# Constant products on TensorE during its waits, and rearranged chains around the experts

### What does this kernel compute?

```python
L0: SAGE mean aggregation          ; causal attention (4 heads, 2 KV heads, rotary) + SwiGLU experts, top 2 of 8
L1: relational messages + one LSTM cell + MLP ; GELU experts, top 2 of 8
L2: graph attention, 8 heads       ; dense GELU experts, top 2 of 8 weights
L3: U-net of 3 pooling levels (top half by score, k = 313, 157, 79) ; hidden layer + top 1 of 8 experts
def _layernorm(x, axis=-1, eps=1e-05):
    m = jnp.mean(x, axis=axis, keepdims=True)
    v = jnp.var(x, axis=axis, keepdims=True)
    return (x - m) / jnp.sqrt(v + eps)
def _rmsnorm(v, w):
    return v * jax.lax.rsqrt(jnp.mean(v * v, axis=-1, keepdims=True) + EPS_RMS) * w
```

### What does the change do?

`stay_busy(bank, times)` multiplies the identity by itself `times` times, 128 columns each, into a PSUM bank that the following work overwrites. It is called with fixed counts at about thirty places ahead of waits of TensorE (some 460 products in one execution). The layer and RMS normalization ahead of the attention are computed from one set of statistics, and so are the two layer normalizations ahead of layer 1's experts (`own_norm` is dropped). The router of layer 1 gives its logits with tokens on the partitions, and its bias is loaded as a row by a new DMA. The ranking uses three element operations in place of four, and the mixing weights are computed behind the row lists. ScalarE runs one small `Exp` ahead of four stages. In layer 3 the places come after all five transposes of hidden rows. Cut to its core:

```diff
+            def load_table(func):
+                act.activation(probe, CONST(const, "ones", 1)[:, 0:1], func)
+            def stay_busy(bank, times):
+                for _ in range(times):
+                    pe.matmul(PS[:, bank, 0:128], ident, ident, start=True, stop=True)
-            def transposes(src, rows_=N, wait=True):
+            def transposes(src, rows_=N, wait=True, busy=0):
...
+                    if part[0][0] == 0:
+                        stay_busy(banks[0], busy)
# layer 0 attention
-                transposes(ROOT)
+                transposes(ROOT, busy=18)
+                    if t == 4:
+                        stay_busy(bank, 5)
+                stay_busy(0, 4)
                 scores(0, 0)
                 scores(0, 1)
+                stay_busy(4, 4)
+                            if steps[m - 1][0] < 3:
+                                pe.wait_ge(pt_copied, 2 * m)
+                                stay_busy(5, (4, 3, 1)[steps[m - 1][0]])
# places(L), slot_table(L), the first block of layers 0, 1 and 3
+                stay_busy(bank, {0: 13, 1: 9, 3: 0}[L])
+                stay_busy(bank, {0: 20, 1: 20, 3: 15}[L])
+                stay_busy(7, 16)
+                stay_busy(7, 15)
+                stay_busy(0, 32)
# layer0_moe, layer1_gnn, layer1_moe, layer2_gnn, layer2_moe, layer3_gnn, layer3_moe
+                transposes(ROOT, busy=14)
+                transposes(XN, busy=62)
+                transposes(ROOT, busy=11)
+                transposes(XN, busy=27)
+                transposes(XN, busy=20)
+                    transposes(xin, rows_, busy=14 if i == 0 else 0)
+                transposes(XN, busy=11)
# behind the LSTM; in the GAT loop; around the pooling
+                stay_busy(4 + n["v"] % 4, 10)
+                    if n_ % NT == 0 and n_:
+                        stay_busy(pt, 4)
+                        if h == 0:
+                            stay_busy(7, 14)
+                    if i == 2:
+                        stay_busy(4 + n["v"] % 4, 13)
+                            stay_busy(bank, (36, 17, 9)[i])
# layer 1's router
-                logits_turned(XT, wv(wr, WR, "l1", KD), KD)
+                logits(XT, wv(wr, WR, "l1", KD), KD)
# normalizations on VectorE
-                layer_norm(X, XN, False, measured=True)
-                rms_norm(normalised=True)
+                layer_and_rms_norm()
-                layer_norm(X, XN, False, measured=True)
-                own_norm()
-                layer_norm(XN, ROOT, True)
+                layer_norm(X, ROOT, True, measured=True, times=1.0 + 1e-5, plus=1e-10)
# ranking
-                dve.tensor_tensor(greater, other, own, ALU.is_gt)
-                link(dve.tensor_tensor(equal, other, own, ALU.is_equal))
-                link(dve.tensor_tensor(gate64[:, 1], gate64[:, 1], before8, ALU.mult))
-                link(dve.tensor_tensor(gate64[:, 0], gate64[:, 0], gate64[:, 1], ALU.add))
+                link(dve.tensor_tensor(greater, other, own, ALU.subtract))
+                link(dve.scalar_tensor_tensor(gate64[:, 1], gate64[:, 0], 0.0, before8, ALU.is_ge, ALU.mult))
+                link(dve.scalar_tensor_tensor(gate64[:, 0], gate64[:, 0], 0.0, gate64[:, 1], ALU.is_gt, ALU.max))
# layer 3's hidden rows on TensorE
-                for t in range(3):
+                for t in range(NT):
                     turn_hidden(t)
                 places(3)
-                for t in range(3, NT):
-                    turn_hidden(t)
```

More of the change, by code:

```diff
@@ L62 @@
 NEG = -1.0e30
-NORMS = 12
 def tiles(n):
@@ L193, in build @@
         act1_full, act1_taken = sem("act1_full"), sem("act1_taken")
+        router_in = sem("router_in")
         skip_ready, msg_ready = sem("skip_ready"), sem("msg_ready")
@@ L259, in build @@
         route = sb("route", [128, 320])
+        l1_br = route[0:TP, 304:304 + NX]
+        probe = sb("probe", [1, 1])[:, :]
         upper = route[0:TP, 0:64].bitcast(BF16)[:, 0:TP]
@@ L530, in layer0_attention @@
                 for t, c0, c in tiles(N):
+                    bank = dve_bank()
+                    if t == 4:
+                        stay_busy(bank, 5)
                     pe.wait_ge(rope_ready, t + 1)
-                    bank = dve_bank()
                     for k in range(3):
@@ L714, in layer1_gnn @@
             def layer1_gnn():
-                transposes(XN)
+                transposes(XN, busy=62)
                 emptied()
@@ L738, in layer1_gnn @@
                 feature_major(wv(w1, W1, "w_ih", KD), KD, 6, ST)
+                pe.wait_ge(dve_free, n["v"])
+                stay_busy(4 + n["v"] % 4, 10)
                 pe.wait_ge(cell_ready, 2)
@@ L827, in turn @@
                     q, pt = n_ % 2, 4 + 2 * (n_ % 2)
-                    pe.wait_ge(gat_exp, n_ + 1)
                     if n_ >= 2:
                         pe.wait_ge(gat_pt, n_ - 1)
+                    if n_ % NT == 0 and n_:
+                        stay_busy(pt, 4)
+                    pe.wait_ge(gat_exp, n_ + 1)
                     for s in range(NT):
@@ L895, in layer3_gnn @@
                     adj = AT if i == 0 else ADJ[i]
-                    transposes(xin, rows_)
+                    transposes(xin, rows_, busy=14 if i == 0 else 0)
                     emptied()
@@ L904, in layer3_gnn @@
                             root_tile(act_bank(), xt, gw(f"ur1_{i}"), c0, c).then_inc(act_full, 1)
+                    emptied()
+                    if i == 2:
+                        stay_busy(4 + n["v"] % 4, 13)
                     pe.wait_ge(diag_ready, i + 1)
-                    emptied()
                     for part in (ts[:4], ts[4:]):
@@ L915, in layer3_gnn @@
                         mm.then_inc(dve_full, 1)
-                    pe.wait_ge(perm_ready, i + 1)
                     for kt, k0, kc in ks:
                         bank = dve_bank()
+                        if kt == 0:
+                            stay_busy(bank, (36, 17, 9)[i])
+                            pe.wait_ge(perm_ready, i + 1)
                         for t, c0, c in ts:
@@ L1100, in add_and_measure, with layer_norm @@
                 link(ins)
-            def layer_norm(src, dst, signal, measured=False):
+            def layer_norm(src, dst, signal, measured=False, times=1.0, plus=1e-5):
                 mv = col[:, 64:64 + NT * 2].rearrange("p (t s) -> p t s", t=NT)
@@ L1110, in layer_norm @@
                 link(ins)
-                rstd(dve.tensor_scalar(col[:, 0:NT], mv[:, :, 1], 1e-5, None, ALU.add))
+                rstd(dve.tensor_scalar(col[:, 0:NT], mv[:, :, 1], times, plus, ALU.mult, ALU.add))
                 for t in range(NT):
@@ L1118, in layer_norm, with layer_and_rms_norm, rms_norm @@
                     link(dve.tensor_copy(col[:, 16:17], col[:, 0:1]))
[L1120 to L1133, removed]
+            def layer_and_rms_norm():
+                mv = col[:, 64:64 + NT * 2].rearrange("p (t s) -> p t s", t=NT)
+                for t in range(NT):
+                    ins = dve.bn_aggr(mv[:, t, :], stats[:, t, :])
+                link(ins)
+                dve.tensor_scalar(col[:, 0:NT], mv[:, :, 1], 1.0, 1e-5, ALU.mult, ALU.add)
+                rstd(dve.tensor_scalar(col[:, 104:104 + NT], mv[:, :, 1], 1.0 + 1e-6, 1e-11, ALU.mult, ALU.add))
+                for t in range(NT):
+                    dve.tensor_scalar(ROOT[:, t, :], X[:, t, :], mv[:, t, 0:1], col[:, 112 + t:113 + t],
+                                      ALU.subtract, ALU.mult).then_inc(xn_ready, 1)
+                for t in range(NT):
+                    ins = dve.tensor_scalar(XN[:, t, :], X[:, t, :], mv[:, t, 0:1], col[:, 8 + t:9 + t],
+                                            ALU.subtract, ALU.mult)
+                link(ins)
+            def rms_norm():
+                for t in range(NT):
+                    ins = dve.tensor_tensor_reduce(ROOT[:, t, :], XN[:, t, :], XN[:, t, :], 1.0, 0.0, ALU.mult,
+                                                   ALU.add, col[:, 24 + t:25 + t])
+                link(ins)
+                rstd(dve.tensor_scalar(col[:, 0:NT], col[:, 24:24 + NT], 1.0 / D, 1e-6, ALU.mult, ALU.add))
                 for t in range(NT):
@@ L1271, in routing @@
                 b = bank()
-                taken(dve.tensor_copy(lg, PS[0:TP, b, 0:NT * NX].rearrange("p (t e) -> p t e", t=NT)))
+                logit = PS[0:TP, b, 0:NT * NX].rearrange("p (t e) -> p t e", t=NT)
+                if L == 1:
+                    dve.wait_ge(router_in, 16)
+                    taken(dve.tensor_tensor(lg, logit, l1_br.unsqueeze(1).broadcast_to([TP, NT, NX]), ALU.add))
+                else:
+                    taken(dve.tensor_copy(lg, logit))
                 own_banks()
@@ L1282, in routing @@
                 greater = gate64[:, 0].rearrange("p t (e j) -> p t e j", e=NX)
-                equal = gate64[:, 1].rearrange("p t (e j) -> p t e j", e=NX)
                 other = by.unsqueeze(2).broadcast_to([TP, NT, NX, NX])
@@ L1296, in routing @@
```

(44 more changed lines are left out.)

### What does the profiler show before the change?

How to read it: one execution, slowest core, us unless ns; L and a number is a source line. 1 busy time by engine, 2 the same in 40 slices (tenths; PEclk the granted TensorE clock), 3 DMA queues, 4 the chain that set the end, 5 groups by cost and what they waited for, 6 DMA issues and landing times.

```text
span 1173.7 us, 13363 instructions
## 1 busy us (share of the span) xinstructions
PE 934.8 (80%) x4608; PEld 711.9 (61%) x4608; DVE 518.3 (44%) x1566; ACT 249.0 (21%) x505; POOL 121.2 (10%) x124
## 2 busy tenths in 40 slices
PE   2899689649999498378967978799796979679496
PEld 2888345549999365168844444587684644355485
DVE  4667677542222321622368887432335051330322
ACT  0000011102222114122245554133101111013210
POOL 1000000012221200034300000000101000000141
PEclk9899857769999799669966888799897996699798
DMA  9000000128887502138330000044100000220672
GB/s 324 38 0 1 0 1 1 44 71 308 316 317 263 197 1 107 44 113 302 105 109 1 1 0 1 1 161 170 73 1 1 0 1 1 107 77 32 215 249 80
DMA packets 24606, 112.41 MB, mean 96 GB/s; under 512 B 3944, under 2 KB 7822, under 8 KB 17381
## 3 DMA queue, kind: packets, MB, share of 16 engines
q1 hardware_dynamic: 18981, 94.90, 22.8%
q0 software_dynamic: 5568, 16.78, 4.1%
HBM read 99.88 MB, written 11.79 MB: 95 GB/s over the span
## 4 chain that ended last, share of the span: by engine, by line
PE 70%; DVE 16%; DMA 5%; issue 4%; ACT 3%; POOL 1%; DVEq 1%; SPq 0%; POOLq 0%; ACTq 0%
PE PS L653 7%; PE PS L496 5%; PE PS L387 5%; PE PS L847 4%; PE PS L400 4%; PE PS L668 4%; PE PS L710 4%; PE PS L1030 4%; PE PS L696 3%; PE PS L458 3%; PE PS L833 2%; PE PS L767 2%; PE PS L379 2%; DMA arena<-flat_rows,route 2%; PE PS L778 2%
## 5 line engine op out<-in xcount | busy, mean ns | idle before, releaser
L653 PE MATMUL PS<-HT,ring 128*128 128x128 f32 x680 | 80.3, 278 | 2.5 <-DVE HT L1235 2.5
L653 PEld LDWEIGHTS PS<-HT,ring 128*128 128x128 f32 x680 | 79.9, 195 | 3.9 <-issue 3.1
L2167 POOL TENSOR_TENSOR col<-col,power 125x5 f32<-125x5 f32 x12 | 14.2, 1180 | 628.6 <-DVE col L1111 518.1
L2198 POOL DMA_INDIRECT slot_rows<-ST,route x46 | 46.5, 1011 | 175.7 <-ACT ST L1981 101.7
L496 PE MATMUL PS<-HT 125*125 125x250 bf16 x480 | 59.0, 290 | 3.6 <-DVE HT L1462 3.6
L1580 DVE TENSOR_TENSOR HT<-HT,PS 128x256 f32<-128x256 f32 (+1 forms) x51 | 19.2, 376 | 96.1 <-ACT HT L1970 77.7
L496 PEld LDWEIGHTS PS<-HT 125*125 125x125 bf16 x480 | 57.8, 149 | 4.7 <-DVE HT L1462 4.7
L833 PE MATMUL PS<-const,HT 125*125 125x125 f32 x200 | 40.6, 345 | 20.2 <-ACT HT L2078 19.9
L847 PE MATMUL PS<-arena,HT 125*33 125x375 f32 (+1 forms) x160 | 55.5, 489 | 0.0
L833 PEld LDWEIGHTS PS<-const,HT 125*125 125x125 f32 x200 | 31.7, 234 | 34.8 <-ACT HT L2078 30.2
L668 PE MATMUL PS<-ring,HT 128*128 128x256 f32 x204 | 46.7, 379 | 0.0
(11 more groups left out here) (398 smaller groups left out, 1784.2 us busy)
## 6 DMA issues: line engine op xcount, KB each, us to landing
ring<-in_experts SPq DMA_DIRECT2D x17, 1386.0 KB, 6.3
ring<-in_experts SPq DMA_DIRECT2D x17, 768.0 KB, 6.2
ring<-in_experts SPq DMA_DIRECT2D x11, 1026.0 KB, 8.0
arena<-in_experts SPq DMA_DIRECT2D x6, 1026.0 KB, 8.3
ring<-in_experts SPq DMA_DIRECT2D x6, 1024.0 KB, 5.7
arena<-in_experts SPq DMA_DIRECT2D x6, 1024.0 KB, 7.0
arena<-in_gnn SPq DMA_DIRECT2D x5, 1024.0 KB, 5.8
ring<-in_experts SPq DMA_DIRECT2D x8, 513.0 KB, 3.6
```

The source lines that it names most:

```text
L653: mm = pe.matmul(PS[:, bank, at:at + SLOTS], both[:, j, k, m * 128:(m + 1) * 128], xs[0][i % 2][:, k, :], start=(k == 0), stop=(k == KD - 1))
```

### How fast was the old version?

| quantity | value |
|---|---|
| median of 3 runs | 1175.84 us (1173.4 to 1176.8) |
| the profiled execution: its own time, its span | 1175.51 us, 1173.7 us |
| mean granted TensorE clock | 0.858 |
| TensorE busy (PE) | 934.8 us, 80% |
| TensorE weight loads (PEld, overlapped) | 711.9 us, 61% |
| VectorE (DVE), ScalarE (ACT), GpSimd (POOL) busy | 518.3, 249.0, 121.2 us |
| chain that ended last: PE, DVE, DMA | 70%, 16%, 5% |

### What did the forecast say?

The prediction took TensorE, often at the lower clock, to set the end for most of the span. Minus 47 us from the clock and minus 20 us from the chains made minus 67 us: 1109 us, range 1078 to 1144 us.

### What happened to the run time?

Change in run time: -3.5%.

The changed kernel takes 1134.98 us (median of 4 runs, 1131.59 to 1142.34) against 1176.32 us before: a ratio of 0.9649, 95% interval 0.9582 to 0.9716. The profiled execution took 1132.14 us, its span is 1130.3 us and its mean granted clock 0.942.

A forecast was written before the change was run, and what follows sets the result against it.

The forecast's parts named there:

- strings' term: Waits of TensorE across the kernel: constant products hold the high clock for the work behind them, minus 47 us.
- half of what the high clock could give back: TensorE's busy time at the low clock, some 190 us, would halve: 95 us at most, half of that taken.
- counted a third: Attention of layer 0: VectorE is busy over 6 us of 8, so only a third of TensorE's gain counts.
- put this loop beside the score loop: Layer 2's attention (GAT) loop: claimed similar to layer 0's attention, where a third of TensorE's gain counts.
- price of a product: Constant products: 125 ns each, so the string of 62 takes 7.8 us of a 16.4 us wait.
- chains' term: Shorter chains of normalization, router, mixing weights, ranking and table loads outside the clock: together minus 20 us.
- piece that was read from the chain: Before layer 1's experts: one normalization round trip less, 5.7 us, and router logits without the turn through ScalarE, about 2 us.
- estimate of 9 us for mixing weights, ranking and table loads: Mixing weights moved behind the row lists, fewer rank operations, earlier table loads: about 9 us in all.
- way to the other side: Clock falls where strings leave waits empty, added products partly late by 25 us: 1181 us; slower had chance 0.04.

### Why the direction was right and the gain too large

The kernel became faster by 41 us; 67 us were forecast, 1109 us against 1134.98 us, inside the range of 1078 to 1144 us. Timed again it took 1145.32 us, 33 us below the kernel before (1178.42 us in that set of runs) and just outside the range; so the mechanism was right, and that the measured time lay inside the range was partly luck.

**The main cause is the strings, through TensorE's clock.** A string is a row of constant products put into a wait of TensorE. With every string left out and the rearranged chains kept, the kernel took 1171.15 us (ratio to before 0.9931) at a mean clock of 0.848; with the strings it takes 1134.98 us at 0.942. That the busy products between waits ran at half speed before, and that work in the waits brings them back, was the right reading: TensorE worked at the low clock for 217 us before and 110 us after, where the forecast had estimated 190 us before. The Trainium skill ("TensorE: Matmul & The Clock Gate", Part 1) says that the slow state is the default, and that activity releases it. The attention's score loop agrees: it went from a clock of 0.69 to 0.97 and from 63.9 to 53.6 us. It does not always come out so: with strings in the attention and the pooling alone, the clock stayed at 0.50 from 148 to 174 us while TensorE was busy 25.27 of these 26 us.

**The strings' term was forecast at 47 us and measured 25 us alone, 26 to 36 us beside the new chains.** The forecast took half of what the high clock could give back, 95 us, and held that few strings would end late. TensorE's share of this came: without the strings' own 125 us its work got shorter by 62 us (934.8 us before, 997.9 - 125.1 us after). What was too cheap is the strings themselves: they stand for 36 us on the chain that ended last. This is an upper bound of what they cost there, since a string that fills its wait to the end stands on the chain as well; how much of it the waits would have taken anyway is not shown. By stretch:
- the pooling's stretch gave 12.7 us, the score loop 11.2 us (7.5 us in the trace with two longer strings), the work around layer 1's experts 5 to 9 us, by trace;
- in the score loop 36 us less at the low clock (39.4 us before, 3.4 us after) could give 18 us at most; more than half of it came, where the forecast counted a third;
- layer 2's attention loop gave nothing: 136.0 us at a clock of 0.81 before, 141.1 us at 0.85 after, and 137.4 us at 0.80 with its strings taken out. The forecast had put this loop beside the score loop. The seven strings at the heads stand on the chain there for 8.5 us (2.00 + 6 x 1.09), and against the loop without its strings the low clock fell only from 54.6 to 41.0 us, worth 7 us at most by the two clock levels;
- ahead of layer 1's graph layer, a string of 14.11 us bought nothing (21.7 us for the stretch behind it, 21.8 us with the strings out), since 2.70 us were left empty behind it, and the work then ran at 0.51. With the string lengthened to the end of the wait the clock stayed at 1.00 there, and the stretch took 19.8 us;
- at the attention's start, strings of 2.34 and 1.13 us on the chain made the stretch from the first projection to the first scores 19.5 us in place of 16.6 us.

**The price of a product was wrong by a factor of nearly two.** The forecast took 8.00 us / 64 = 125 ns for a product, but a float32 product leaves two records. The string of 62 left 124 records in 14.11 us at full clock, 228 ns each: not 7.8 us. All strings together took 125 us where 58 us were reckoned. The long waits had room for it, but it hid the strings that end late.

**The chains' term was forecast at 20 us and measured 8 us alone (0.7%), 7 to 17 us beside the strings.** The piece that was read from the chain came: normalization and routing of layer 1 fell from 38.8 to 32.1 us with the chains alone, 6.7 us where 7.7 us were forecast. The estimate of 9 us for mixing weights, ranking and table loads is not to be found in the traces at that size. And with the chains alone other stretches, in which no product was changed, got longer at a lower clock: layer 2's loop 3.7 us, the stretch with the LSTM 3.3 us, layer 2's experts 1.6 us. The LSTM's stretch took 42.6 us before, 45.9 us with the chains alone and 44.8 us with the chains and strings in two other places; with its own string it took 42.6 to 42.7 us in all five traces. In it TensorE waited 3.05 us before and 3.10 us with the chains alone; behind the first wait the clock was 1.00, behind the second it fell, and eight product records took 4.50 us in place of 2.37 us. Layer 2's experts took 65.2 us in both kernels with the old chains and 66.1 to 66.8 us in the six traces with the new ones. So it repeats in these two stretches; which part of the new order causes it was not tried. In this kernel, microseconds saved on a chain were partly given back elsewhere.

**The way to the other side, that the strings end late and the clock falls in what they leave empty, happened in places but not in the sum.** The forecast priced it at 25 us of late strings; at most 36 us stand on the chain, but TensorE's other work gained more. With the strings the attention's start took 2.9 us more than without them (19.5 against 16.6 us), and layer 2's loop 1.4 us more (141.1 against 139.7 us).

What stays open: whether strings and chains help each other. The two alone multiply to 0.9717; together the kernel measured 0.9649 (0.9582 to 0.9716), and 0.9724 (0.9669 to 0.9780) when it was timed again.

### What carries over to other kernels?

Where the granted clock is low while TensorE is busy and ends last, constant products in the wait ahead are worth trying; judge each string by the stretch behind it, by its clock and by its length, and take it out where its own time on the chain is more than the clock gives back. A string that stops short of its wait's end can be worth nothing (21.7 us against 21.8 us here), and a saved wait can be worth more if a string then reaches its end: one shorter chain gave 6.7 us alone and 8.4 to 10.3 us beside the strings. Count products, not records, when a string is sized.

### What did the runs show of the hardware that was not expected?

The same stretch of code met the clock differently from one trace to the next. The score loop with the same strings took 53.6 to 53.7 us at a clock of 0.97 in three traces, 57.2 and 57.3 us at 0.89 in two, and 63.0 us at 0.77 in one, because the clock was 0.50 there from 148 to 174 us (us, then busy time (count) of TensorE, its weight loads, VectorE, ScalarE, GpSimd; clock; DMA share, GB/s; the changed kernel, then the one with strings in two places and its stretch of low clock):

```profile
151.40:205.00 53.60, 46.64 (x210) 32.48 (x210) 45.41 (x111) 11.47 (x20) 0.00 (x0) 0.97 0.00 1
```

```profile
152.30:215.30 63.00, 57.96 (x209) 40.09 (x209) 45.97 (x111) 11.46 (x20) 0.00 (x0) 0.77 0.00 1
148.00:174.00 26.00, 25.27 (x78) 18.28 (x78) 12.83 (x43) 3.91 (x9) 0.00 (x0) 0.50 0.00 1
```

TensorE was busy 25.27 of 26.00 us in that stretch and still stayed at the low level, so a busy engine in the records is not proof of the high clock. In both loops VectorE did the same 45 to 46 us of work. The ten runs of the changed kernel spread over 16 us, shorter where the mean clock is higher (0.927 to 0.949), the ten with the strings left out over 6 us (0.848 to 0.858). The kernel before, without strings, spreads as much: its 24 runs go from 1170.60 to 1186.88 us, 16 us (0.848 to 0.860 in 20 of them).
